# A linear-attention and FP4 feed-forward layer: w_down's last half tile in one pass, and other places for the weight work in the first four chunks

## What was changed

The padding columns of `hq` now get a second copy of the last 64 features, and rows 64 to 127 of the last tile of `wd_hi` get w_down's low part, so the last tile's high-by-high pass also covers its high-by-low pass, and the second pass takes 5 tiles in place of 6. In the first chunks the weight jobs' places, the first norm of the third half, the low parts of Wo and the steps that quantize move; products of zeros run before and after the first transposes; the first v runs by parts in place of by tiles; the first q and k run in another order, with two pairs of q ahead of the wait for k's weights. A one-element Silu runs ahead of the first norm.

```diff
-        JOBS_AT = {(0, "attend"): (0,), (0, "update"): (1,), (0, "end"): (2,), (1, "scores"): (3,),
-                   (1, "project"): (4,), (1, "end"): (5,), (2, "update"): (6,), (2, "end"): (7,)}
+        JOBS_AT = {(0, "begin"): (0,), (0, "attend"): (1,), (1, "scores"): (2,), (1, "attend"): (3,),
+                   (1, "project"): (4,), (1, "out"): (5,), (2, "attend"): (6,), (3, "attend"): (7,)}
...
 (TensorE: first v)
+            def project_first_v():
+                pe.wait_ge(wv_hi_ready, 2)
+                dst = {}
+                for n in range(2):
+                    pe.wait_ge(xT_hi_ready, n + 1)
...
+                        product(dst[t, n], lambda kt: xT_hi[:, kt, t, at], lambda kt: wv_hi[:, kt, cols], KD,
+                                first=True)
+                pe.wait_ge(attn_w_ready, 2)
...
+                        product(dst[t, n], lambda kt: xT_hi[:, kt, t, at], lambda kt: wv_lo[:, kt, cols], KD)
...
+                        pe.wait_ge(xT_ready, n + 1)
...
+                        product(dst[t, n], lambda kt: xT_lo[:, kt, t, at], lambda kt: wv_hi[:, kt, cols], KD, last=True
+                                ).then_inc(v_projected, 1)
...
 (TensorE: down)
-                product(dst, lambda kt: hqT_hi[:, kt, :], lambda kt: wd_lo[:, kt, :], KF)
+                product(dst, lambda kt: hqT_hi[:, kt, :], lambda kt: wd_lo[:, kt, :], KF - 1)
...
+            def idle_products(n, cols):
+                for _ in range(n):
+                    pe.matmul(bank[bank_of["qk", "first", 2]][:, 0:cols], state_flat[:, 0:P], state_flat[:, 0:cols],
+                              start=True, stop=True)
+
+            pe.wait_ge(state_cleared, 1)
+            idle_products(3, 512)
             pe.wait_ge(constants_ready, 6)
             turn_x(0, "first", 0)
-
-            pe.wait_ge(wv_hi_ready, 2)
-            for t in range(HALF):
-                project_v(0, "first", 0, t, 2 * t)
-
+            idle_products(2, 256)
+            project_first_v()
+            pe.wait_ge(attn_w_ready, 3)
+            project_qk(0, "first", 0, 0, 2)
             pe.wait_ge(attn_w_ready, 4)
-            project_qk(0, "first", 0, 0, PAIRS)
+            project_qk(0, "first", 0, 2, PAIRS)
...
 (TensorE: step)
                 turn_weights(jobs_at(g, "attend"))
-                turn_weights(jobs_at(g, "update"))
                 if g in (2, 3):
                     pe.wait_ge(ffn_w_ready, first_turn_of(GATE_UP_JOBS if g == 2 else len(ffn_jobs)))
+                if g == 3:
+                    pe.wait_ge(down_w_stacked, KD)
...
 (GpSimd)
+            def twice(src, scale):
+                pool.tensor_tensor(blocks(hq[:, FFN:FPAD], PAD_BLOCKS),
+                                   blocks(src[:, FFN - PAD_BLOCKS * FP4_BLOCK:FFN], PAD_BLOCKS),
+                                   each(scale[:, HB - PAD_BLOCKS:HB], PAD_BLOCKS), ALU.mult)
...
             def scale_h(n):
                 pool.wait_ge(h_grid_ready, n + 1)
+                if n == 0:
+                    pool.wait_ge(ffn_w_turned, first_turn_of(len(ffn_jobs)))
+                twice(h_scaled, h_scale)
...
 (VectorE: low part of a weight job)
+                    if job >= GATE_UP_JOBS:
+                        dve.wait_ge(ffn_w_ready, m + 1)
+                        dve.tensor_copy(wd_hi[FPAD - FFN:P, KF - 1, cols],
+                                        wd_lo[FPAD - FFN:P, KF - 1, cols].bitcast(F32)).then_inc(down_w_stacked, 1)
...
 (VectorE: ahead of chunk 0)
-            for n in (4, 5):
-                src, hi, lo = attn_weights[n]
-                low(lo, src, hi, attn_w_hi, n - 1, wo_w_ready)
             quantize_begin(0)
             quantize_begin(1)
             quantize_end(0)
             quantize_begin(2)
             quantize_end(1)
-            quantize_end(2)
+
+            def low_wo(n):
+                src, hi, lo = attn_weights[4 + n]
+                low(lo, src, hi, attn_w_hi, n + 3, wo_w_ready)
...
 (VectorE: step; before, chunk 0 had begin 3, end 3 and begin 4; chunk 1 had end 4, begin and end 5,
  begin and end 6, begin and end 7, around the same places)
                 if is_step(0):
-                    quantize_begin(3)
+                    low_wo(0)
                 if is_step(1):
-                    quantize_end(4)
-                    quantize_begin(5)
+                    quantize_begin(4)
...
+                if is_step(2):
+                    quantize_end(6)
...
                 if is_step(0):
-                    quantize_end(3)
+                    low_wo(1)
+                else:
+                    low_ffn_weights(jobs_at(g, "attend"))
                 if is_step(1):
-                    quantize_begin(6)
-                low_ffn_weights(jobs_at(g, "update"))
+                    quantize_end(4)
+                    end_x()
+                    quantize_begin(5)
+                if is_step(2):
+                    quantize_begin(7)
...
                 if is_step(0):
-                    quantize_begin(4)
+                    low_ffn_weights(jobs_at(g, "attend"))
+                    quantize_end(2)
+                    quantize_begin(3)
                 if is_step(1):
-                    quantize_begin(7)
+                    quantize_end(5)
+                if is_step(2):
+                    begin_x()
+                    quantize_end(7)
+                    end_x()
...
+                if is_step(0):
+                    quantize_end(3)
                 if is_step(1):
-                    quantize_end(7)
-                low_ffn_weights(jobs_at(g, "end"))
+                    quantize_begin(6)
```

More of the change, by code:

```diff
@@ L72, in build_program @@
     XB, HB = DIM // FP4_BLOCK, FFN // FP4_BLOCK
+    PAD_BLOCKS = (FPAD - FFN) // FP4_BLOCK
     HALF_PAIRS = PAIRS // 2
@@ L146, in build_program @@
         bank = [banks_all[:, k, :] for k in range(8)]
+        state_flat = state[:].rearrange("p n e -> p (n e)")
         turn = [t.rearrange("p (j t) -> p j t", t=P) for t in bank]
@@ L158, in build_program @@
         ffn_w_turned, ffn_w_hi, ffn_w_ready = sem("ffn_w_turned"), sem("ffn_w_hi"), sem("ffn_w_ready")
+        down_w_stacked = sem("down_w_stacked")
         zeroed, masked, constants_ready = sem("zeroed"), sem("masked"), sem("constants_ready")
-        cleared = sem("cleared")
+        cleared, state_cleared = sem("cleared"), sem("state_cleared")
         x_loaded = sems("x_loaded", 2)
@@ L234, in build_program, with qk_tile @@
         QK_ORDER = [0, 4, 2, 6, 1, 5, 3, 7]
+        FIRST_QK_ORDER = [0, 2, 4, 6, 1, 3, 5, 7]
+        def qk_tile(u, n):
+            return (QK_ORDER if u else FIRST_QK_ORDER)[n]
         first = [("x", "first", 0)] + [("v", "first", n) for n in range(2 * HALF)]
@@ L308, in build_program @@
         w_scales = [h_scale[:], w_scale[:, 0, :], w_scale[:, 1, :], w_scale[:, 2, :]]
[L309 to L312 removed]
+        w_stage = [hid[:], h_scaled[:], silu[:].rearrange("p h f -> p (h f)")]
+        W_BANKS = [("xq", 0, 0), ("gate_up", 0, 0), ("xq", 1, 0), ("hq", 1, 0), ("hq", 1, 0), ("hq", 1, 0),
+                   ("hq", 2, 0), ("hq", 2, 1), ("hq", 3, 1), ("hq", 3, 0)]
         def ffn_turns(job):
@@ L400, in _ @@
                 load_ffn_weight(n)
+                if n == 4:
+                    load_x(2, 0)
             def step(b, c):
                 g, u = CHUNKS * b + c, UNITS * b + c // 2
-                if c % 2 == 1 and exists(u + 2, ALL_HALVES):
+                if c % 2 == 1 and g > 1 and exists(u + 2, ALL_HALVES):
                     load_x(u + 2, c // 2)
@@ L433, in turn_x, with project_v @@
                 last.then_inc(xT_turned, 1)
-            def project_v(b, c, u, t, first=0):
+            def project_first_v():
[3 more added lines that the diff above has]
+                    pe.wait_ge(xT_hi_ready, n + 1)
+                    cols, at = slice(n * 512, (n + 1) * 512), key_order(n * PAIRS // 2)
+                    for t in range(HALF):
+                        k = banks.take(pe, ("v", "first", 2 * t + n), 0, v_ready, lambda b, t=t, n=n: 2 * t + n + 1)
+                        dst[t, n] = bank[k][:]
+                        product(dst[t, n], lambda kt: xT_hi[:, kt, t, at], lambda kt: wv_hi[:, kt, cols], KD,
+                                first=True)
+                pe.wait_ge(attn_w_ready, 2)
+                for n in range(2):
+                    cols, at = slice(n * 512, (n + 1) * 512), key_order(n * PAIRS // 2)
+                    for t in range(HALF):
+                        product(dst[t, n], lambda kt: xT_hi[:, kt, t, at], lambda kt: wv_lo[:, kt, cols], KD)
+                for t in range(HALF):
+                    for n in range(2):
+                        pe.wait_ge(xT_ready, n + 1)
+                        cols, at = slice(n * 512, (n + 1) * 512), key_order(n * PAIRS // 2)
+                        product(dst[t, n], lambda kt: xT_lo[:, kt, t, at], lambda kt: wv_hi[:, kt, cols], KD, last=True
+                                ).then_inc(v_projected, 1)
```

(123 more changed lines are left out.)

14 lines of the change are left out of this document (2 added, 12 removed).

## The program it belongs to

```python
def attn_ref(x, Wq, Wk, Wv, Wo, bo):            # 16 heads of 64
    q, k, v = heads(x @ Wq), heads(x @ Wk), heads(x @ Wv)
    q, k = relu(q) + EPS, relu(k) + EPS
    k_cumsum = cumsum(k, axis=2)
    context = cumsum(einsum('bhnd,bhne->bhnde', k, v), axis=2)
    D_inv = 1.0 / einsum('bhnd,bhnd->bhn', k_cumsum, q)
    attn = einsum('bhnd,bhnde,bhn->bhne', q, context, D_inv)
    return merge(attn) @ Wo + bo

def ffn_ref(x, w_gate, w_up, w_down):           # 704 hidden features
    h = silu(fp4_linear(x, w_gate)) * fp4_linear(x, w_up)
    return fp4_linear(h, w_down)

x = x + attn_ref(layernorm(x), Wq, Wk, Wv, Wo, bo)
x = x + ffn_ref(layernorm(x), w_gate, w_up, w_down)
```

## Where the time went without the edit

| | before |
|---|---|
| time, median of 3 (range) | 1633.78 us (1631.95 to 1634.77) |
| profiled execution: time, span | 1635.12 us, 1633.4 us |
| TensorE busy in the span | 1583.6 us (97%), 24484 matmuls |
| VectorE, ScalarE, GpSimd busy | 1153.8, 671.0, 445.4 us (71%, 41%, 27%) |
| mean granted clock of TensorE | 0.992 |
| TensorE's longest waits before 135 us | 7.2 us for the first xn, 5.7 us for wu_lo |
| TensorE's longest waits after 135 us | 6.2 us for hq (2 times), 3.1 us for xqT_lo (2 times) |

### Its profile

One profiled execution on the slowest core, in us unless ns is written; L12 is line 12 of the kernel. 1 busy time (PEld: TensorE's weight loads), 2 busy tenths in 40 slices (PEclk: granted clock), 3 DMA queues, 4 the chain that ended last, 5 costly groups with the idle time before them and its releaser, 6 DMA issues.

```text
span 1633.4 us, 55418 instructions
## 1 busy us (share of the span) xinstructions
PE 1583.6 (97%) x24484; PEld 1493.7 (91%) x24484; DVE 1153.8 (71%) x2439; ACT 671.0 (41%) x1272; POOL 445.4 (27%) x631
## 2 busy tenths in 40 slices
PE   7799999999999999999999999999999999999976
PEld 6789999999999999999999999999999999999975
DVE  8777676677676677676677666777667767667665
ACT  5344444343444434444443444434444443444322
POOL 3332232222232222232222232222232222232211
PEclk9999999999999999999999999999999999999998
DMA  4100000000000000000000000000000000000000
GB/s 144 44 3 15 9 12 15 12 15 15 14 6 15 12 15 15 10 11 15 12 15 15 15 5 15 12 15 15 15 6 15 12 15 15 15 5 15 8 9 11
DMA packets 22013, 26.82 MB, mean 16 GB/s; under 512 B 1808, under 2 KB 20752, under 8 KB 21776
## 3 DMA queue, kind: packets, MB, share of 16 engines
q1 hardware_dynamic: 21776, 23.27, 4.5%
HBM read 14.88 MB, written 8.39 MB: 14 GB/s over the span
## 4 chain that ended last, share of the span: by engine, by line
PE 93%; DVE 4%; issue 1%; ACT 1%; DMA 1%; SPq 0%; POOLq 0%; POOL 0%; DVEq 0%
PE bank L422 66%; PE bank L660 3%; PE bank L533 3%; PE bank L568 3%; PE bank L522 3%; PE bank L484 3%; PE bank L700 3%; PE bank L604 3%; PE bank L630 1%; PE bank L650 1%; PE bank L678 1%; PE bank L506 1%; PE bank L432 1%; DMA qkT<-in_L_attn_Wk 1%; PE bank L512 0%
## 5 line engine op out<-in xcount | busy, mean ns | idle before, releaser
L823 ACT ACTIVATE qkT<-bank 128x512 f32<-128x512 f32 x256 | 152.8, 598 | 290.4 <-PE bank L422 228.7
L1096 POOL TENSOR_SCALAR qkT<-qkT 128x512 f32<-128x512 f32 x256 | 185.1, 729 | 284.2 <-ACT qkT L823 283.9
L422 PE MATMUL bank<-xT_hi,wqk_hi 128*128 128x256 f32 x1024 | 213.9, 290 | 0.6 <-DVE wu_lo L1169 0.6
L422 PE MATMUL bank<-xT_hi,wqk_lo 128*128 128x256 f32 x1024 | 203.4, 280 | 0.0
L422 PE MATMUL bank<-xT_lo,wqk_hi 128*128 128x256 f32 x1024 | 203.4, 279 | 0.0
L1115 POOL TENSOR_TENSOR rstd<-var,minus_half 128x1 f32<-128x1 f32 x64 | 35.0, 547 | 457.1 <-DVE var L1373 457.1
L422 PEld LDWEIGHTS bank<-xT_hi,wqk_hi 128*128 128x128 f32 x1024 | 155.7, 189 | 4.1 <-DVE wu_lo L1169 0.8
L422 PEld LDWEIGHTS bank<-xT_lo,wqk_hi 128*128 128x128 f32 x1024 | 156.4, 188 | 0.0
L422 PEld LDWEIGHTS bank<-xT_hi,wqk_lo 128*128 128x128 f32 x1024 | 156.3, 188 | 0.0
L1078 POOL TENSOR_TENSOR hq<-h_scaled,h_scale 128x704 f32<-128x704 f32 x64 | 92.4, 1444 | 219.2 <-DVE h_scaled L1216 219.2
L1169 DVE TENSOR_TENSOR hqT_lo<-bank,hqT_hi 128x512 fp32r<-128x512 f32 (+1 forms) x128 | 67.8, 552 | 95.6 <-ACT hqT_hi L947 92.9
(11 more groups left out here) (171 smaller groups left out, 3913.5 us busy)
## 6 DMA issues: line engine op xcount, KB each, us to landing
x_in<-in_L_attn_x SPq DMA_DIRECT2D x32, 256.0 KB, 2.8
out<-out_sb SPq DMA_DIRECT2D x64, 128.0 KB, 1.7
qkT<-in_L_attn_Wq SPq DMA_DIRECT2D x1, 1024.0 KB, 8.6
qkT<-in_L_attn_Wk SPq DMA_DIRECT2D x1, 1024.0 KB, 10.8
probs<-in_L_attn_Wv SPq DMA_DIRECT2D x1, 512.0 KB, 5.2
k_tok<-in_L_attn_Wv SPq DMA_DIRECT2D x1, 512.0 KB, 6.6
attn<-in_L_attn_Wo SPq DMA_DIRECT2D x1, 512.0 KB, 11.9
x<-in_L_attn_Wo SPq DMA_DIRECT2D x1, 512.0 KB, 12.4
```

The costliest lines, as they stand in the source:

```text
L422: at = pe.matmul(dst, lhs_at(kt), rhs_at(kt), start=first and kt == 0, stop=last and kt == k_tiles - 1)
L823: act.activation(flat(qkT[:, 2 * m:2 * m + 2, :]), bank[bank_of["qk", c, n]][:], ACT.Relu).then_inc(qk_relu, 1)
L1096: pool.tensor_scalar(at, at, QK_EPS, 1.0, ALU.add, ALU.mult).then_inc(qk_ready, 1)
```

## Expected

TensorE was taken to bound the kernel: 1633.8 - 7.6 (products) - 5 (idle) - 1 (clock) - 2.5 (first v) + 2 (w_down wait) = 1619.7, say 1619.5 us, range 1611.5 to 1626.5.

## Timing with the edit

Run time stayed within half a per cent, down by 0.2%.

| | before | changed |
|---|---|---|
| time, median (range) | 1633.2 us (1631.79 to 1634.77, 20 executions) | 1629.49 us (1625.09 to 1633.33, 20 executions) |
| ratio, 95% interval | | 0.998 [0.9972, 0.9987] |
| profiled execution: time, span | 1635.12 us, 1633.4 us | 1628.64 us, 1626.9 us |
| TensorE's matmuls recorded | 24484 | 24430 |
| VectorE, GpSimd busy | 1153.8, 445.4 us | 1119.5, 471.4 us |

The kernel is faster by 0.2%, 3.3 us by the ratio, where 14.3 us were forecast. The changed kernel's times also spread over 8.2 us where the old one's spread over 3.0. A profile shows one execution, and the two profiled ones are 6.5 us apart where the medians are 3.7 apart.

The account below looks back on a forecast made before the run.

Parts of the forecast that it names:

- the product in each chunk: Down projection: one 128x256 product of eighteen fewer per chunk, 0.118 us each, over 64 chunks 7.6 us faster.
- the opening: First chunks: 5 us of idle time, 1 us of clock and 2.5 us at first v back, less 2 us charged.
- strongest way to a slower time: Chunks 1 to 3: TensorE waits longer on VectorE and ScalarE, eating 10 us more than saved, about 1636 us; slower 0.04.
- I charge 2 us: Chunk 3: last w_down job waits on its low part behind the transposes and attention's normalization; 2 us slower, an estimate.
- into chunk 2 and later: Opening: two jobs' worth of VectorE's weight quantizing moves there, bringing back about half of 11.1 us idle, 5 us.
- The clock: Between 29.35 and 67 us, granted clock down to 0.91: 1 us of the 2.4 us it costs comes back.
- The first v products: First v in the opening, 9.01 us: dummy products ahead and high parts first give back some 2.5 us.
- comes off the end almost whole: From 135 us on, other engines have slack, so a product taken out of a chunk shortens the kernel by nearly its time.
- some tenths in the last chunks: GpSimd's 64-column multiply ahead of each hq: expected off the path, except for some tenths in the last chunks.

Follow-up runs that it names:

- the first experiments: Four runs: down projection's part alone, new places alone, wait for w_down later, both waits moved; beside 20 executions of the kernel before, median 1634.25 us.

## Review

### Why the prediction was wrong

The forecast was 1619.5 us, 14.3 us faster; measured was 1629.5 us, a ratio of 0.998 [0.9972, 0.9987]. The sum had two halves, and both came short. The main cause is that the new places make TensorE wait 3.72 us in chunk 2 and 3.44 us in chunk 3, with half clock behind each, and so give back what they win before: with both waits taken away the kernel took 1622.69 us. The direction was right, but only by the product in each chunk; the opening, from which nearly half of the gain was to come, added nothing clear of noise.

- **The opening: forecast 6.5 us net, measured 0.8 us (-0.8 to 2.5). This is the larger miss and the main cause.** The new places by themselves, with the down projection as before, took 1634.28 us against 1634.25 us. Their gain is there and larger than forecast: TensorE opens chunk 2 at 68.28 us in place of 83.37, 15.1 us ahead. Then 13.1 us go again before chunk 4 opens, by two waits that the new places make (3.72 us and 3.44 us), by some shorter ones, and by half clock after each of the two. With both waits taken away and the rest of the change as it is, the ratio is 0.993 [0.9918, 0.9942], 8 us more gain than the change. The prediction had named this mechanism as its strongest way to a slower time, TensorE waiting on VectorE and ScalarE in chunks 1 to 3, but held a slower kernel for unlikely (0.04) and charged only one of the waits.
- **The step that failed: "I charge 2 us" for the last w_down job, which now sits in chunk 3.** The wait was named, and its place was right: the low part behind attention's normalization, 1.01 us, and two small copies. But TensorE stood 3.44 us for it and ran at half clock for a stretch behind it, so this term of the sum was too small. Moving only this wait, from ahead of the q and k products to ahead of the down projection, brought 4.2 us (ratio 0.9954 [0.9943, 0.9966] in place of 0.998).
- **The wait that the sum put at nothing: chunk 2's x.** The prediction moved two weight jobs' worth of VectorE work "into chunk 2 and later" and gave it no price there. The square of weight job 6, at the end of chunk 1, stood ahead of x's high part in ScalarE's order, ScalarE idled 3.81 us for VectorE there, and TensorE 3.72 us for what follows. Putting that square and the start of its job behind the parts of x and xq brought another 3.9 us.
- **The clock: forecast 1 us back; in the profiled execution it came back at one place and was lost at two.** Between 29 and 67 us the granted clock rose from 0.91 to 1.00. That isn't had every time: in the profiled execution of the kernel with only the wait in chunk 3 moved, whose opening is the same code, it was 0.91 again, and chunk 2 opened at 71.15 us. Between 70 and 85 us it fell from 1.00 to 0.89 and between 104 and 116 us from 1.00 to 0.86, behind idle stretches of 3.72 and 3.44 us; at half clock a pair of v products starts 0.85 us after the last in place of 0.47. With both waits gone both windows are at 1.00. The Trainium skill, page "TensorE: Matmul & The Clock Gate", Part 1, section "What's actually happening", has it that "the default state is throttled, and activity releases the throttle"; this trace agrees, with 0.89 and 0.86 after the waits and 1.00 without them.
- **The first v products: 2.5 us forecast from products of zeros ahead and the high parts first.** All 24 take 6.0 us where they took 9.0, so 3.0 us. This step held.
- **The product in each chunk: forecast 7.6 us, measured 3.4 us (1.8 to 5.1).** This is the kernel before with one product of eighteen fewer, the second multiply and the stacked low part, ratio 0.9979. The product's own time is gone from the trace in full, 0.115 us a chunk, but one product taken out with nothing added gave only 4.2 us (0.9974 [0.9963, 0.9984]): the step "comes off the end almost whole" failed there, as 2.4 us came back at the products of q with state and probs, where the profile names no wait for another engine. In the profiled execution of the whole change it held between chunk 4 and the last sequence, 1362.6 us where 1369.8 were, but the last sequence to the end took 132.6 us where it had taken 129.9. The multiply on GpSimd, charged "some tenths in the last chunks", was mis-sized too. Those tenths are there: TensorE's two waits for hq near the end grew from 6.2 to 6.6 us in sum. But put alone into the kernel before, it cost 3.4 us (ratio 1.0021 [1.0013, 1.003]), though beside the missing product its cost can't be told from nothing (4.2 us gained without it, 3.4 with it). How the rest of the product's saving splits between the multiply, the gaps and the clock is left open.

How the multiply costs time isn't settled either: between chunk 4 and the last sequence TensorE shows no wait for it. The Trainium skill, page "SBUF — State Buffer", section "SBUF: two separate sides", says that only the port pair of VectorE and GpSimd is contended and that TensorE never waits on anyone. This trace agrees on the first: beside GpSimd's hq multiply the last VectorE step that quantizes x takes 1.50 us, and 0.42 us once the small multiply stands ahead. By that rule the 3.4 us come through VectorE or through order, not through TensorE's reads. Longer work of VectorE as a whole isn't it: with the multiply alone VectorE is busy for 1121.6 us where it was 1153.8. Which other step it is, no run here shows.

### What to carry to other kernels

Work that is moved out of a crowded stretch has a price where it lands: for every step moved, look at what stands behind it in the order of its new engine and whether TensorE waits for that, as x's high part stood behind the square here. A wait should stand ahead of the first use: one wait moved down was worth 4.2 us, more than the 3.3 us that the whole change had brought. And where two halves of a change can be undone apart, time them apart: a gain of 0.2% hid one half that gave 3.4 us and one that gave nothing but held 8 us, shut in by two waits.

### What the runs showed of the hardware

Products taken off a TensorE that is busy for 97% of the span gave back about half their spacing: without 64 products of 0.118 us, 7.6 us, and with nothing else changed, the kernel ended 4.2 us earlier (2.6 to 6.0). A multiply of 64 columns on GpSimd, 0.35 us long and off every wait that the profile names but two near the end, cost 3.4 us over 64 chunks when nothing else was changed. The same multiply made VectorE's busy time 32 us shorter, as a VectorE step that took 1.50 us beside GpSimd's longer multiply now started before that one and took 0.42 us.

The spread of a kernel's times follows its granted clock: over the 20 executions of the change the span goes from 1623.4 us at a mean clock of 0.993 to 1631.6 us at 0.988. Its mean clock over them is 0.9904, and 0.9919 in the 20 executions of the kernel before that ran beside the first experiments; 0.0015 of 1628 us is 2.4 us, an estimate of what the lower clock costs. One profiled execution of each kernel can mislead by as much: the two differ by 6.5 us where the medians differ by 3.7, as the changed kernel's was 0.9 us under its median and the old kernel's 1.9 us over its own.
